# Value products of an attention layer: three terms of rounded parts replaced by plain fp32 products, stages in a new order

## The chip, the cores and the metric

The kernel runs on one core of one Trainium2 chip. The metric is the device time of one execution in microseconds (us); lower is better. Five engines run their own instruction streams and meet only at semaphores: TensorE (PE in the profile, its weight loads PEld), VectorE (DVE), ScalarE (ACT), GpSimd (POOL) and SyncE (SP), which here only issues transfers.

## The reference

Two layers over a batch of 8 sequences of 128 tokens and 256 channels, fp32 in and out.

Layer 0 is an RWKV block (layer norm, token shift, five mixed inputs, a decayed state scan of 8 channels per head, group norm, gate, output projection, feed-forward). Its result of one sequence, taken as 128 channels x 256 positions, is `z` of layer 1; `u` is the context of that sequence. Layer 1 is an attention of 16 heads of width 64, with one pair of weights for positions 0 to 127 and another for 128 to 255:

```
h = Wqkv_i @ z[:, chunk i] + Winj_i @ u[:, chunk i]      # 3072 x 128 per chunk
q, k, v = split(h, 3);  rq = q + bias
prob = softmax(rq.T @ k / 8);  out = v @ prob.T
y = Wo @ out + bo + z;  z_out = (y - mean) * rsqrt(var + 1e-5)
```

## The kernel before

**Steps and sections.** The work is a software pipeline over the batch. One step handles the attention of sequence `b`, the back half (BACK) of the RWKV block of sequence `b+1` and the front half (FRONT) of `b+2`, so that three sequences are in flight. Ahead of the steps, section `pro0` runs FRONT for sequence 0 and `pro1` FRONT for 1 and BACK for 0. Then come the steps: `first` (b=0), `loop` (b=1 to 5, a hardware loop), `pre` (b=6, no FRONT), `last` (b=7, attention only) and a tail.

**A step.** It goes over 8 pairs of heads, p = 0 to 7. On TensorE pair p does: `scores` of p (`scores`, L1169), the stages of phase `a`, `project` for pair p+1 (q and k, L1139), `turn` (transposes of the probabilities of p-1, L1182), the stages of phase `b`, `attend` of p-2 (L1194), the stages of phase `c`. The other engines have lists of their own (SLOTS, L82). Which RWKV or value stages stand in a phase is written out by hand in SCHEDULE (L69); what runs in `pro0` and `pro1` in BEFORE (L74). All engines follow the same order of stages, each doing its part: in `attT`, for example, TensorE transposes, ScalarE applies the affine, VectorE the gate.

**Scratch banks.** Stages with a product use two PSUM banks in turn, in the order of the stages (`scratch_plan`, L94). TensorE waits in `scratch` (L1017) until the use two before has been read.

**Value stages.** V00, V01, V10 and V11 (half `oh` of the heads, chunk `lt`) make v for a 128 x 512 block each. A value stage multiplies rounded parts in the type fp32r: `zu_hi` is z and u rounded, `zu_lo` what is left, `wv_hi` and `wv_lo` the same for the weights. The terms are hi*hi, hi*lo and lo*hi for z and for u: 6 products of 512 columns (L1163 to L1166). ScalarE copies the bank to `v1_sb` (L627).

**Splits.** Stage `split` makes `zu_hi` on ScalarE (L644, L646) and `zu_lo` on GpSimd (L456), once in a step, right after the first q and k of the step. The weights are split once, in `pro1`: they land in the buffers `prob` and `probT` and are rounded by `hi0`, `hi1` on ScalarE (L690) and subtracted by `lo0`, `lo1` on VectorE (L1006); no engine may use `prob` before.

**Other products.** q and k are plain fp32 products (L1151, L1152: 8 products of 128 columns for a pair, which the profile shows as 16 instructions, as it shows two for every fp32 product). The scores are fp32r products.

**Fillers.** In `pro0` and `pro1` TensorE runs pairs of instructions on a constant (L1286) ahead of stages; FILL (L81) counts them, 150 products in all, 300 instructions.

**SyncE's queue.** In each step of the loop it is: store of the result of b-1 (waits until VectorE has copied it, `OT'`), load of u, load of x (waits on `xhat` and `takex` of GpSimd).

Of the kernel before, what the change touches and what calls it, by code (L numbers as in the profile page):

```python
# [1356 lines left out]
```

## Time and profile before

| | |
|---|---|
| median of 3 runs | 574.4 us (573.14 to 574.79) |
| the profiled execution | 573.96 us, its span 571.0 us |
| granted TensorE clock, mean | 0.996 of full speed |
| TensorE busy | 545.7 us, 96% of the span |
| VectorE, ScalarE, GpSimd busy | 381.1, 363.6, 224.2 us |
| one step of the loop | 64.2 to 64.3 us |

The span begins with the first instruction and ends with the last; the run's own time lies 2.96 us above it. Matmul instructions overlap at their ends, so that the row of one instruction shows a longer duration than the distance to the next: the distance of two starts is what an instruction takes of TensorE's time.

### The profile page before, as it was taken

The page shows a single profiled execution, that of the slowest core. Times are in us where ns is not written, and L with a number is a line of the kernel's source. Part 1 is how long each engine was busy: PE and PEld are TensorE (multiplying, and loading weights), DVE is VectorE, ACT ScalarE, POOL GpSimd, SP SyncE. Part 2 cuts the span into 40 slices and gives each one's busy share as a digit, 9 for nine tenths or more (in the row PEclk, how much of TensorE's full clock was granted, in tenths as well). Part 3 has the DMA queues.
Part 4 walks back from the last instruction along what each step waited for, and adds up shares of the span by engine and source line. Part 5 has one row for each costly group of instructions (what it writes and reads, how often), then busy time and mean ns, then how long its engine had stood idle before and what let it go on. Part 6 is the DMA issues. An engine that isn't in the chain of part 4 may idle for free.

```text
span 571.0 us, 12783 instructions
## 1 busy us (share of the span) xinstructions
PE 545.7 (96%) x4492; PEld 457.5 (80%) x4492; DVE 381.1 (67%) x899; ACT 363.6 (64%) x1108; POOL 224.2 (39%) x255
## 2 busy tenths in 40 slices
PE   8999979999999999999999999999999999999985
PEld 7888877887888797887888797887888787878763
DVE  3576876686668666786668666786668567644552
ACT  1314247884678647884678647884678657866791
POOL 2453553343533453343533453343533452221220
PEclk9999999999999999999999999999999999999998
DMA  6740000000000000000000000000000000000000
GB/s 212 308 190 10 2 2 1 1 21 2 1 2 2 28 0 0 0 0 28 0 0 0 28 0 0 0 0 28 0 0 0 20 1 2 1 11 0 2 2 18
DMA packets 6077, 13.11 MB, mean 23 GB/s; under 512 B 992, under 2 KB 4640, under 8 KB 5280
## 3 DMA queue, kind: packets, MB, share of 16 engines
q1 hardware_dynamic: 6048, 12.72, 6.2%
q8 instruction: 19, 0.31, 0.2%
q14 instruction: 10, 0.08, 0.0%
HBM read 11.67 MB, written 1.05 MB: 22 GB/s over the span
## 4 chain that ended last, share of the span: by engine, by line
PE 80%; DVE 7%; ACT 6%; POOL 2%; issue 2%; DMA 2%; SPq 1%; POOLq 0%; DVEq 0%; ACTq 0%
PE s_ps L1177 9%; PE qk_ps L1151 9%; PE o_ps L1202 9%; PE qk_ps L1152 9%; PE t_ps L1190 8%; PE scr L1165 6%; PE scr L1033 5%; PE o_ps L1286 5%; PE scr L1211 4%; PE scr L1026 4%; PE scr L1101 3%; ACT prob L599 2%; DMA x_sb<-in_x 2%; PE scr L1063 2%; PE scr L1039 1%
## 5 line engine op out<-in xcount | busy, mean ns | idle before, releaser
L599 ACT ACTIVATE prob<-s_ps,nmax 128x256 f32<-128x256 f32 x256 | 119.4, 478 | 35.1 <-DVE nmax L874 35.0
L874 DVE TENSOR_REDUCE nmax<-s_ps 128x2 f32<-128x512 f32 x128 | 82.4, 685 | 40.8 <-PE s_ps L1177 40.8
L1151 PE MATMUL qk_ps<-z_sb,wqk_sb 128*128 128x128 f32 x512 | 101.8, 281 | 0.0
L1152 PE MATMUL qk_ps<-u_sb,wqk_sb 128*128 128x128 f32 x512 | 99.0, 275 | 0.0
L467 POOL TENSOR_TENSOR prob<-prob,rden 128x512 f32<-128x512 f32 x64 | 66.6, 1040 | 77.3 <-DVE rden L882 77.3
L426 POOL TENSOR_TENSOR chain<-states,kr_sb 128x512 f32<-128x512 f32 x32 | 42.3, 1325 | 116.7 <-DVE states L789 116.7
L1151 PEld LDWEIGHTS qk_ps<-z_sb,wqk_sb 128*128 128x128 f32 x512 | 77.7, 191 | 3.8
L1152 PEld LDWEIGHTS qk_ps<-u_sb,wqk_sb 128*128 128x128 f32 x512 | 77.7, 192 | 0.0
L608 ACT ACTIVATE prob<-prob,rden 128x256 f32<-128x256 f32 x128 | 58.2, 505 | 26.8 <-DVE rden L882 26.8
L1202 PE MATMUL o_ps<-probT,v_sb 128*64 128x256 f32 x512 | 69.4, 391 | 0.7 <-ACT attnT L621 0.4
L1190 PE MATMUL t_ps<-ident,prob 128*128 128x128 f32 x512 | 66.8, 274 | 2.5 <-ACT probT L614 2.0
L591 ACT ACTIVATE q_hi<-qk_ps,cst 128x256 fp32r<-128x256 f32 x64 | 30.3, 474 | 59.0 <-PE qk_ps L1152 59.0
L1190 PEld LDWEIGHTS t_ps<-ident,prob 128*128 128x128 f32 x512 | 57.8, 141 | 6.4 <-POOL prob L467 3.0
L449 POOL TENSOR_TENSOR hrstd<-hve,minus_half 128x32 f32<-128x32 f32 x8 | 43.5, 5435 | 35.9 <-DVE hve L817 35.9
L867 DVE SCALAR_TENSOR_TENSOR q_lo<-qk_ps,cst,q_hi 128x256 fp32r<-128x256 f32 x64 | 30.7, 480 | 40.1 <-ACT k_hi L592 39.9
L599 ACT ACTIVATION_READ_ACCUMULATOR prob<-s_ps,nmax 128x1 f32 x256 | 53.9, 210 | 0.0
L1202 PEld LDWEIGHTS o_ps<-probT,v_sb 128*64 128x64 f32 x512 | 31.5, 136 | 23.0 <-issue 10.0
L878 DVE COPY probT<-t_ps 128x512 f32<-128x512 f32 x64 | 42.7, 668 | 9.6 <-PE t_ps L1190 9.6
L614 ACT ACTIVATE probT<-t_ps 128x512 f32<-128x512 f32 x64 | 37.5, 586 | 13.9 <-PE t_ps L1190 13.9
L1177 PE MATMUL s_ps<-k_hi,q_hi 64*128 64x256 f32 x256 | 43.0, 330 | 3.1 <-DVE k_lo L869 2.7
L1177 PEld LDWEIGHTS s_ps<-k_hi,q_hi 64*128 64x128 f32 x256 | 24.5, 184 | 23.5 <-issue 10.7
L1286 PE MATMUL o_ps<-ident 128*128 128x128 f32 x300 | 39.4, 286 | 2.1 <-POOL ident L501 2.1
(141 smaller groups left out, 1075.2 us busy)
## 6 DMA issues: line engine op xcount, KB each, us to landing
l0w_sb<-in_l0w SPq DMA_DIRECT2D x2, 1024.0 KB, 6.6
wqk_sb<-in_wqkv SPq DMA_DIRECT2D x1, 2048.0 KB, 8.8
wqk_sb<-in_winj SPq DMA_DIRECT2D x1, 2048.0 KB, 13.2
x_sb<-in_x SPq DMA_DIRECT2D x8, 128.0 KB, 2.2
u_in<-in_ctx_in SPq DMA_DIRECT2D x8, 128.0 KB, 2.1
prob<-in_wqkv SPq DMA_DIRECT2D x1, 1024.0 KB, 16.0
probT<-in_winj SPq DMA_DIRECT2D x1, 1024.0 KB, 17.1
out_z<-o_sb SPq DMA_DIRECT2D x8, 128.0 KB, 1.7
```

The source lines that it names most:

```text
L449: pool.tensor_tensor(hrstd[:, :], hve[:, :], minus_half[:, :], ALU.pow).then_inc(hrstd_s, 1)
L467: pool.tensor_tensor(x, x, r, ALU.mult).then_inc(norm_s[h], 1)
L599: last = act.activation(prob[:, par, h, it, :], s_ps[h][:, it, :], ACT.Exp, bias=nmax[:, par, h, it:it + 1], accum_out=prob_sum[:, par, h, ...
L608: last = act.activation(prob[:, p % 2, h, it, :], prob[:, p % 2, h, it, :], ACT.Copy, scale=rden[:, p % 2, h, it:it + 1])
L874: dve.tensor_reduce(nmax[:, p % 2, h, :], s_ps[h][:, :, :], AX.X, ALU.max, negate=True).then_inc(max_s, 1)
L878: dve.tensor_copy(probT[:, p % 2, 1, :, :], t_ps[1][:, :, :]).then_inc(probT_s[1], 1)
L1151: pe.matmul(dst, wqk_sb[:, 0, lt, o], z_sb[:, lt * P:(lt + 1) * P], start=True, stop=False)
L1152: last = pe.matmul(dst, wqk_sb[:, 1, lt, o], u_sb[:, lt * P:(lt + 1) * P], start=False, stop=True)
L1177: last = pe.matmul(s_ps[h][:, it, :], q[rows, p % 2, it * P:(it + 1) * P], k[rows, p % 2, :], start=(i == 0), stop=(i == 2))
L1190: last = pe.transpose(t_ps[h][:, jt, it * P:(it + 1) * P], prob[:, p % 2, h, it, jt * P:(jt + 1) * P], ident[:, :])
L1202: last = pe.matmul(o_ps[h * DH:(h + 1) * DH, :], v1_sb[:, jt, p, h * DH:(h + 1) * DH], probT[:, p % 2, h, jt, :], start=(jt == 0), stop=(j ...
L1286: pe.matmul(o_ps[:, 0:P], ident[:, :], ident[:, :], start=True, stop=True)
```

## The change

The value stages multiply z_sb and u_sb with the weights as they were loaded, as plain fp32 products: 2 products of 512 columns in place of 6. The stage `split`, the weight splits and their semaphores go, and the weights land in a buffer of their own. SCHEDULE, BEFORE, FILL (140 products in all, 280 instructions) and three of the lists in SLOTS are new.

```diff
-SCHEDULE = {(0, 'start'): ['ln1', 'split', 'xhat', 'red'], (0, 'a'): ['yh', 'xT'], (0, 'c'): ["Y'", 'V00', 'mixin'], (1, 'a'): ['hrstd', 'mix0'], (1, 'b'): ['mix1', 'V01'], (1, 'c'): ['attT'], (2, 'a'): ['mix2'], (2, 'b'): ["YT'", 'dec1'], (3, 'a'): ['wo', 'xhat2', 'dec2', "yst'"], (3, 'c'): ['x2T', 'kr', "yn'", 'V10', 'vg'], (4, 'a'): ['V11', 'vr0', 'takex', 'scan0'], (5, 'a'): ['vr1', 'scan1'], (5, 'b'): ['vr2'], (6, 'a'): ['scan2'], (7, 'a'): ['vr3', 'scan3', 'kkrr'], (7, 'c'): ["OT'", 'ffn']}
+SCHEDULE = {(0, 'start'): ['ln1', 'red', 'xhat'], (0, 'a'): ['yh', 'xT'], (0, 'b'): ["Y'"], (0, 'c'): ['V00', 'mixin'], (1, 'a'): ['mix0', 'hrstd', 'mix1'], (1, 'b'): ['attT'], (1, 'c'): ['V01'], (2, 'a'): ['mix2'], (2, 'b'): ['dec1', "YT'", "yst'"], (3, 'a'): ['wo', 'xhat2'], (3, 'b'): ['dec2', 'kr', 'vg'], (3, 'c'): ['x2T', 'V10'], (4, 'a'): ['V11', 'vr0', 'scan0'], (4, 'b'): ["yn'"], (5, 'a'): ['vr1', 'scan1'], (6, 'a'): ['vr2', 'scan2'], (6, 'b'): ['takex'], (7, 'a'): ['vr3', 'scan3', 'kkrr'], (7, 'b'): ["OT'"], (7, 'c'): ['ffn']}
-BEFORE = {... 'pro1': ['ln1', 'xhat', 'red', 'yh', 'xT', 'hi0', 'lo0', 'mixin', 'mix0', 'hrstd', 'mix1', 'attT', 'mix2', 'dec1', 'wo', 'dec2', 'xhat2', 'kr', 'x2T', 'vg', 'vr0', 'vr1', 'takex', 'scan0', 'scan1', 'hi1', 'kkrr', 'vr2', 'scan2', 'vr3', 'ffn', 'scan3', 'lo1']}
+BEFORE = {... 'pro1': ['red', 'ln1', 'xhat', 'yh', 'xT', 'mixin', 'mix0', 'hrstd', 'mix1', 'attT', 'mix2', 'dec1', 'wo', 'xhat2', 'dec2', 'kr', 'x2T', 'takex', 'vg', 'vr0', 'scan0', 'vr1', 'scan1', 'kkrr', 'vr2', 'vr3', 'scan2', 'ffn', 'scan3']}
-SLOTS = {... 'act': ['exp0', 'qk', 'exp1', 'a', 'norm', 'b', 'turned', 'c', 'attended'], 'dve': ['max0', 'max1', 'a', 'qk', 'sums', 'b', 'turned', 'c'], 'pool': ['a', 'c', 'norm', 'b'], ... 'act0': ['turned', 'attend6', 'qk', 'start', 'attend7'], ...}
+SLOTS = {... 'act': ['exp0', 'qk', 'exp1', 'a', 'b', 'turned', 'norm', 'c', 'attended'], 'dve': ['max0', 'max1', 'a', 'qk', 'b', 'sums', 'turned', 'c'], 'pool': ['a', 'norm', 'c', 'b'], ... 'act0': ['attend6', 'turned', 'qk', 'start', 'attend7'], ...}
-            sp.dma_start(wv_in[0], wqkv[:, :, 2 * HD:3 * HD]).then_inc(in_wv0, 16)
-            sp.dma_start(wv_in[1], winj[:, :, 2 * HD:3 * HD]).then_inc(in_wv1, 16)
+            sp.dma_start(wv_sb[:, 0, :, :], wqkv[:, :, 2 * HD:3 * HD]).then_inc(in_wv0, 16)
+            sp.dma_start(wv_sb[:, 1, :, :], winj[:, :, 2 * HD:3 * HD]).then_inc(in_wv1, 16)
-                if name == "split":
-                    pool.wait_ge(zu_hi_s, b + 1)
-                    for n, src in enumerate((z_sb, u_sb)):
-                        last = pool.tensor_tensor(zu_lo[:, n, :], src[:, :], zu_hi[:, n, :], ALU.subtract)
-                    last.then_inc(zu_lo_s, 1)
-                if name == "split":
-                    act.wait_ge(z_s, b + 1)
-                    act.activation(zu_hi[:, 0, :], z_sb[:, :], ACT.Copy)
-                    act.wait_ge(u_s, b + 1)
-                    act.activation(zu_hi[:, 1, :], u_sb[:, :], ACT.Copy).then_inc(zu_hi_s, 1)
-                    act.activation(wv_hi[:, n, :, :], wv_in[n], ACT.Copy).then_inc(wv_hi_s, 1)
-                    dve.tensor_tensor(wv_lo[:, n, :, :], wv_in[n], wv_hi[:, n, :, :], ALU.subtract).then_inc(wv_lo_s, 1)
                 if name == "V00":
-                    pe.wait_ge(zu_lo_s, b + 1)
+                    pe.wait_ge(z_s, b + 1)
+                    pe.wait_ge(u_s, b + 1)
                     if section == "first":
-                        pe.wait_ge(wv_lo_s, 2)
+                        pe.wait_ge(in_wv0, 16)
+                        pe.wait_ge(in_wv1, 16)
-                terms = [(n, x, w) for n in range(2) for x, w in ((zu_hi, wv_hi), (zu_hi, wv_lo), (zu_lo, wv_hi))]
-                for i, (n, x, w) in enumerate(terms):
-                    last = pe.matmul(ps[:, :], x[:, n, lt * P:(lt + 1) * P], w[:, n, lt, o], start=(i == 0),
-                                     stop=(i == len(terms) - 1))
+                for n, x in enumerate((z_sb, u_sb)):
+                    last = pe.matmul(ps[:, :], x[:, lt * P:(lt + 1) * P], wv_sb[:, n, lt, o], start=(n == 0), stop=(n == 1))
```

FILL ahead of the last stages of `pro1`, in products: before `hi1` 5, `vr2` 0, `scan2` 7, `vr3` 5, `ffn` 0, `scan3` 11, `lo1` 4; after `kkrr` 1, `vr2` 3, `vr3` 1, `scan2` 2, `ffn` 1, `scan3` 10. Ahead of `vr0` 5 before and 4 after, ahead of `scan0` 2 and 2. Between `mix0` and `wo`: before `mix1` 4, `attT` 4, `mix2` 4; after `mix1` 4, `attT` 6, `mix2` 2, `dec1` 3.

## Rows read from the trace of the kernel before

**Rows 1.** Busy time by stretch, two of the five loop steps: length, engines, clock.
```profile
142.40:206.68 64.28, 63.27 (x526) 52.73 (x525) 46.48 (x113) 44.69 (x138) 27.36 (x31) 1.00 0.03 7
335.19:399.51 64.32, 63.25 (x525) 52.73 (x525) 46.49 (x113) 44.68 (x138) 27.38 (x31) 1.00 0.02 6
```
**Rows 2.** TensorE in order of time, one loop step: start, us, instructions, idle before.
```profile
280.18 0.44 PE L1039 MATMUL scr<-ident,att 128*128 128x128 f32 x2 [0.74 <-DVE x L753]
...
289.85 0.39 PE L1151 MATMUL qk_ps<-z_sb,wqk_sb 128*128 128x128 f32 x2
290.07 0.39 PE L1152 MATMUL qk_ps<-u_sb,wqk_sb 128*128 128x128 f32 x2
...
295.53 0.39 PE L1165 MATMUL scr<-wv_hi,zu_lo 128*128 128x512 f32 x1
295.76 0.39 PE L1165 MATMUL scr<-wv_hi,zu_hi 128*128 128x512 f32 x1
...
296.46 1.03 PE L1026 MATMUL scr<-l0w_sb,x 128*128 128x256 f32 x4
297.33 1.05 PE L1033 MATMUL scr<-x,l0w_sb 128*128 128x128 f32 x8
...
327.94 0.39 PE L1177 MATMUL s_ps<-k_hi,q_hi 64*128 64x256 f32 x2 [0.22 <-DVE k_lo L869]
```
**Rows 3.** The chain that ended last: start, us, what; V00, V10, V11 of step 1; V01 of step 6.
```profile
142.40 1.40 PE scr L1165 x6
...
166.72 1.41 PE scr L1165 x6
...
170.79 1.59 PE scr L1165 x6
...
469.00 1.41 PE scr L1165 x6
```
**Rows 4.** VectorE in order of time, the end of the prologue.
```profile
65.19 0.42 DVE L861 SCALAR_TENSOR_TENSOR z_sb<-rtanh,x 128x256 f32<-128x256 f32 x1
65.53 1.23 DVE L789 TENSOR_TENSOR_SCAN states<-w_rep,chain 128x516 f32<-128x516 f32 x1
66.67 2.27 DVE L1006 TENSOR_TENSOR wv_lo<-probT,wv_hi 128x2048 fp32r<-128x2048 f32 x1
```
**Rows 5.** GpSimd in order of time, the same stretch.
```profile
63.51 1.19 POOL L426 TENSOR_TENSOR chain<-states,kr_sb 128x512 f32<-128x512 f32 x1 [1.17 <-DVE states L789]
...
66.83 3.15 POOL L426 TENSOR_TENSOR chain<-states,kr_sb 128x512 f32<-128x512 f32 x1 [2.14 <-DVE states L789]
```
**Rows 6.** The chain, the end of the prologue up to the first scores.
```profile
60.71 2.68 PE o_ps L1286 x24
63.39 0.44 PE scr L1101 x4
...
71.60 0.34 DVE k_lo L869
```
**Rows 7.** TensorE in order of time: end of the prologue, steps 0 and 6.
```profile
64.53 3.51 PE L1286 MATMUL o_ps<-ident 128*128 128x128 f32 x30
...
67.88 0.39 PE L1151 MATMUL qk_ps<-z_sb,wqk_sb 128*128 128x128 f32 x2
...
71.99 0.39 PE L1177 MATMUL s_ps<-k_hi,q_hi 64*128 64x256 f32 x2 [1.16 <-DVE k_lo L869]
...
79.07 1.16 PE L1052 MATMUL scr<-xin,w_sb 128*128 128x128 f32 x8 [1.88 <-DVE xin L744]
...
87.87 0.41 PE L1039 MATMUL scr<-ident,att 128*128 128x128 f32 x2 [0.79 <-DVE x L753]
...
467.91 1.09 PE L1190 MATMUL t_ps<-ident,prob 128*128 128x128 f32 x8 [0.46 <-POOL prob L467]
```
**Rows 8.** ScalarE in order of time, pairs 3 and 4 of a loop step.
```profile
363.50 2.20 ACT L568 ACTIVATE chain<-v_sb 128x512 f32<-128x512 f32 x4
...
367.42 0.48 ACT L591 ACTIVATE q_hi<-qk_ps,cst 128x256 fp32r<-128x256 f32 x1 [0.54 <-PE qk_ps L1152]
```

More of the change, by code:

```diff
@@ L70 @@
 ORDER = [name for p in range(NP) for phase in ("start", "a", "b", "c")
          for name in SCHEDULE.get((p, phase), [])]
-BEFORE = {'pro0': ['ln1', 'xhat', 'xT', 'mixin', 'mix0', 'takex', 'mix1', 'mix2', 'dec1', 'dec2', 'kr', 'vg', 'vr0', 'scan0', 'vr1', 'scan1', 'vr2', 'vr3', 'scan2', 'scan3'], 'pro1': ['ln1', 'xhat', 'red', 'yh', 'xT', 'hi0', 'lo0', 'mixin', 'mix0', 'hrstd', 'mix1', 'attT', 'mix2', 'dec1', 'wo', 'dec2', 'xhat2', 'kr', 'x2T', 'vg', 'vr0', 'vr1', 'takex', 'scan0', 'scan1', 'hi1', 'kkrr', 'vr2', 'scan2', 'vr3', 'ffn', 'scan3', 'lo1']}
+BEFORE = {'pro0': ['ln1', 'xhat', 'xT', 'mixin', 'mix0', 'mix1', 'mix2', 'takex', 'dec1', 'dec2', 'kr', 'vg', 'vr0', 'scan0', 'vr1', 'vr2', 'scan1', 'vr3', 'scan2', 'scan3'], 'pro1': ['red', 'ln1', 'xhat', 'yh', 'xT', 'mixin', 'mix0', 'hrstd', 'mix1', 'attT', 'mix2', 'dec1', 'wo', 'xhat2', 'dec2', 'kr', 'x2T', 'takex', 'vg', 'vr0', 'scan0', 'vr1', 'scan1', 'kkrr', 'vr2', 'vr3', 'scan2', 'ffn', 'scan3']}
@@ L75 @@
 HOLDS = {
-    "pro0": FRONT, "pro1": FRONT + BACK + ["hi0", "lo0", "hi1", "lo1"], "first": FRONT + BACK + L1_STAGES,
+    "pro0": FRONT, "pro1": FRONT + BACK, "first": FRONT + BACK + L1_STAGES,
     "loop": FRONT + BACK + L1_STAGES + LATE, "pre": BACK + L1_STAGES + LATE, "last": L1_STAGES + LATE, "tail": LATE,
 }
-FILL = {('pro0', 'xT'): 9, ('pro0', 'mixin'): 11, ('pro0', 'dec2'): 2, ('pro0', 'vr1'): 2, ('pro0', 'vr2'): 7, ('pro1', 'red'): 15, ('pro1', 'vr0'): 5, ('pro1', 'vr3'): 5, ('pro0', 'scan1'): 6, ('pro1', 'mix2'): 4, ('pro1', 'hi1'): 5, ('pro0', 'vr0'): 2, ('pro1', 'mixin'): 6, ('pro1', 'mix1'): 4, ('pro0', 'mix1'): 5, ('pro1', 'xT'): 11, ('pro1', 'scan3'): 11, ('pro1', 'x2T'): 1, ('pro1', 'yh'): 2, ('pro1', 'mix0'): 3, ('pro1', 'lo1'): 4, ('pro1', 'scan2'): 7, ('pro0', 'ln1'): 5, ('pro0', 'dec1'): 3, ('pro1', 'lo0'): 1, ('pro1', 'attT'): 4, ('pro0', 'scan2'): 5, ('pro1', 'scan0'): 2, ('pro0', 'scan3'): 1, ('pro0', 'vr3'): 2}
@@ L82 @@
-SLOTS = {'pe': ['scores', 'a', 'project', 'turn', 'b', 'attend', 'c'], 'act': ['exp0', 'qk', 'exp1', 'a', 'norm', 'b', 'turned', 'c', 'attended'], 'dve': ['max0', 'max1', 'a', 'qk', 'sums', 'b', 'turned', 'c'], 'pool': ['a', 'c', 'norm', 'b'], 'pe0': ['attend6', 'turn', 'project', 'start', 'attend7'], 'act0': ['turned', 'attend6', 'qk', 'start', 'attend7'], 'dve0': ['turned', 'start', 'qk']}
+FILL = {('pro0', 'xT'): 9, ('pro0', 'mixin'): 9, ('pro0', 'dec2'): 1, ('pro0', 'vr2'): 5, ('pro1', 'red'): 17, ('pro1', 'vr0'): 4, ('pro0', 'scan1'): 5, ('pro0', 'vr0'): 8, ('pro1', 'mixin'): 11, ('pro1', 'mix1'): 4, ('pro0', 'mix1'): 5, ('pro1', 'xT'): 11, ('pro1', 'scan3'): 10, ('pro1', 'mix0'): 3, ('pro1', 'scan2'): 2, ('pro0', 'ln1'): 1, ('pro0', 'dec1'): 3, ('pro1', 'attT'): 6, ('pro0', 'scan2'): 5, ('pro1', 'scan0'): 2, ('pro0', 'scan3'): 1, ('pro0', 'vr3'): 5, ('pro1', 'ln1'): 2, ('pro1', 'ffn'): 1, ('pro1', 'vr3'): 1, ('pro1', 'dec1'): 3, ('pro1', 'kkrr'): 1, ('pro1', 'mix2'): 2, ('pro1', 'vr2'): 3}
@@ L83 @@
+SLOTS = {'pe': ['scores', 'a', 'project', 'turn', 'b', 'attend', 'c'], 'act': ['exp0', 'qk', 'exp1', 'a', 'b', 'turned', 'norm', 'c', 'attended'], 'dve': ['max0', 'max1', 'a', 'qk', 'b', 'sums', 'turned', 'c'], 'pool': ['a', 'norm', 'c', 'b'], 'pe0': ['attend6', 'turn', 'project', 'start', 'attend7'], 'act0': ['attend6', 'turned', 'qk', 'start', 'attend7'], 'dve0': ['turned', 'start', 'qk']}
 SECTIONS = {
```

20 lines of the change are left out of this document (3 added, 17 removed).

## The prediction

> **What bounds the kernel now.** I read the page first: TensorE is busy 545.7 of 571.0 us, but a busy matmul row includes its overlapping tail, so that share alone proves little. The stretches by time settle it: in a loop step (64.28 us) TensorE is busy for all but 1.0 us, while VectorE has 46.5, ScalarE 44.7 and GpSimd 27.4 us of work, at full clock [rows 1]. The five loop steps take 64.23 to 64.32 us each. Then I went along TensorE in order of time and looked only at what stands in brackets, its idle time: in a loop step there are two waits, 0.74 us ahead of `attT` and 0.22 us ahead of the first scores [rows 2]. So what TensorE is given to do in a step is paid in full, and there is 0.96 us of waiting that an order of stages can win back. The prologue (the first 68 us) and the step 0 behind it are different: there chains of dependent work through VectorE and GpSimd set the end, and TensorE waits or runs fillers [rows 6, 7]. Sums are made against the profiled execution (span 571.0, run 573.96 us) and then set on the median, 574.4, 0.44 higher. A change of less than 0.3% (1.7 us) can't be told from none here.
>
> **A value stage before.** From start to start an fp32r instruction of 512 columns takes 0.23 us (295.53 to 295.76) [rows 2]; six and a small entry cost give the 1.40, 1.41 and 1.59 us that the chain shows for V00, V10 and V11, and 1.41 for V01, 5.81 us in a step [rows 3]. V11 comes right behind the scores and costs 0.18 more, the price of changing over there.
>
> **A value stage after.** No fp32 product of 512 columns is in the trace. The nearest: four instructions of 256 columns (two products) take 0.87 us (296.46 to 297.33), 0.2175 each; two of 128 columns take 0.22, 0.11 each [rows 2]. Doubling the 256-column one gives 0.435 for an instruction of 512, going on along the line from 128 to 256 gives 0.2175 + 2 x 0.1075 = 0.43. Two products are four instructions: 1.72 to 1.74 us. I take 1.72, and 0.10 more for V11, which still stands behind fp32r scores as a plain fp32 product. A step then has 4 x 1.72 + 0.10 = 6.98 us, which is 1.17 more than 5.81, or 9.4 us in 8 steps if nothing covers it. Bounds: with the changeover gone altogether 6.88 (+1.07); if an fp32 product gets the pace of the fp32r rows, 8 passes of 0.233 = 1.86 for a stage, +1.7 in a step.
>
> The Trainium skill, FP8 and Floating Point Precision, section TensorE Precision Notes, says that true fp32 is four passes through the array. By that rule, with one pass for each fp32r term, a stage goes from 6 passes to 8, a third more: an estimate of 1.87 instead of 1.40 us, against the 1.72 that the 256-column rows point to. It speaks against the change, and is the fourth case below.
>
> **What goes.** The split costs ScalarE two copies, GpSimd two subtractions, all off TensorE's path in a loop step: V00 starts several us behind them, and both engines have waits before their next urgent work. I cost their removal at nothing in the steps. Were ScalarE the bound, it would be a gain. The load into `wv_sb` is the same transfer at the same place in SyncE's queue; it lands long before step 0, so nothing for that either.
>
> **The prologue's end.** Here the removal counts. Now: z is ready at 65.61 and the last scan runs from 65.53 to 66.76; then VectorE subtracts the weights (`lo1`) until 68.94, and only behind it come the statistics of `ln1`, whose result TensorE's first scores wait for, since q_lo and k_lo are queued behind `xhat` [rows 4]. Meanwhile GpSimd's last `receive` takes 3.15 us where the one before took 1.19 [rows 5]. GpSimd's `ln1` is queued behind it, so k_lo ends at 71.94 [rows 6] and the scores start at 71.99 [rows 7]. After: between vr1 and ffn there are 8 products of fillers in place of 19; at 0.11 an instruction that is 1.8 in place of 4.2 us of TensorE, and the 24 instructions of 2.68 us ahead of vr3 sit on the chain [rows 6]. VectorE's own work (multiplications and scans) then sets the pace, and I get z at about 64.0, 1.6 earlier, and the last scan from 64.1 to 65.3. A `receive` of 1.19 ends at 66.5; from there to the end of k_lo it takes 1.96 as now (69.98 to 71.94), so the scores start at 68.5. TensorE's project comes in time: 20 filler instructions (2.2 us) in place of 30 behind ffn, and 1.8 us of project. That is 3.4 us earlier. Between mix0 and `wo` there are 15 filler products in place of 12, 0.7 us, of which I count 0.3 on the chain: I take -3.1. Bounds: -1.2 if the 3.15 us stays; -4.3 if the whole chain moves with TensorE alone.
>
> The slow `receive` [rows 5] overlaps with the subtraction of two SBUF operands on VectorE from 66.67 to 68.94 [rows 4]. The Trainium skill, GPSIMD Engine Reference, section Specifications, says that GpSimd shares its SBUF interfaces with VectorE and contends with instructions of two SBUF inputs; by it the 2 us go with `lo1`, and without it the sum would be 1.9 us higher.
>
> **Step 0.** V00's 0.32 us lies in the 1.88 us that TensorE waits for `xin` ahead of `mixin`: nothing. The wait of 0.79 us ahead of `attT` goes [rows 7], see the loop. V01, V10, V11 cost 0.85. Sum +0.1.
>
> **Five loop steps.** In pair 1 the order was V01, then `attT`; TensorE waited 0.74 us for `att` and the bank that VectorE reads for mix1 [rows 2]. Now `attT` comes first. It would have to wait longer, by V01's length, if nothing else moved. But it now takes the bank of mix0, not that of mix1, and VectorE multiplies `att` right behind mix0. Before it, TensorE has the scores, mix0, a project of 1.8 us and a turn: about 4.7 us from the start of the pair, against some 3.8 for `att`. So it doesn't wait, and V01 covers the read of mix1. The 0.22 ahead of the first scores hangs on the load of x: SyncE issues it only behind the store, the store waits for `OT'`, and that now stands one `attend` (1.0 us) earlier. So 0.22 goes as well. `takex`, on which the same load waits, moves from pair 4 to pair 6 on GpSimd; still ahead of `OT'` in pair 7, so free; it would cost its lateness directly if it came behind. Each step: +1.17 - 0.74 - 0.22 = +0.2, in five +1.0.
>
> **Moves that I cost at nothing.** `kr` and `vg` go ahead of attend 1 in pair 3, so that ScalarE's four copies of 2.20 us [rows 8] now stand ahead of its `turned` and `norm`. Queued behind: probT of pair 2, the norm of pair 3, `attended`, the exps of pair 4 and then q_hi of pair 5. TensorE's cover is attend, V10, scores, V11, vr0 and project; V10, V11 and project alone are 5.2 us, over twice the copies. `vr2` moves behind scores 6; VectorE has waits there. `YT'`, `yn'` are short.
>
> **Steps 6 and 7.** In step 6 the turn of pair 0 waits for GpSimd (0.46) [rows 7], which hides V00's 0.32. V01 costs 0.31, the others 0.54; the gate in front of max 2 is reached some 0.7 us earlier: +0.1 after all. Step 7 has no `attT` and TensorE goes from V to scores without waits: the full +1.17.
>
> **Sum.** -3.1 + 0.1 + 1.0 + 0.1 + 1.2 = -0.7: run 573.3, on the median's footing 573.7, say 573.6.
>
> **The rivals.**
> 1. *They cancel* (likeliest, 0.50): 573.6, own range 571.8 to 575.6.
> 2. *The start gives more and the loop nothing back* (0.20): scores start at 67.7 (-4.3) and the 0.2 in a loop step is hidden by small gaps between dependent instructions: -4.3 + 0.1 + 0 + 0.1 + 1.2 = -2.9, 571.5. For it: fillers lie on the chain in several places [rows 6]. Against: the project still needs z, and a step has just 1.0 us without a matmul row [rows 1].
> 3. *A new wait* (0.20), the one on the other side: ScalarE's copies [rows 8] hold back the exps of pair 4 and so q_hi of pair 5, and TensorE waits ahead of scores 5 in each of the six steps with FRONT. The most is 2.20 us a step (+13); at 0.5 it is +3.0 and 576.6. It is slower than no change from 0.4 us a step on (6 x 0.4 = 2.4, against the -0.7). Against it: the cover above, and in the present order q_hi of pair 5 waits 0.54 for TensorE [rows 8].
> 4. *Four passes at the fp32r pace* (0.08): 1.86 in place of 1.72, in 31 stages that nothing covers: +4.4, 578.0. Against: the 256-column row has 0.109 for 256 columns and pass, the fp32r one 0.117 [rows 2].
> Anything else, 0.02.
>
> **How the numbers follow.** Faster means under 572.7: 0.13 of case 1 and 0.18 of case 2, 0.31. Slower means over 576.1: 0.03 of case 1, 0.16 of 3 and all of 4, 0.27. The rest, 0.42, is within 0.3%. The range from 571.0 to 577.5 leaves out half of case 4, some of 2 and the bad end of 3: about 0.2.
>
> **What would show it.** The distance from the start of one value stage to the next stage: 1.72 (1.86 for case 4). Loop steps of 64.5, no wait ahead of `attT`, none or a small one ahead of the first scores. The first scores at 68.9, and the last `receive` of the prologue at 1.2 us. A bracket ahead of scores 4 or 5, or attend 2, is case 3. The prediction is wrong if a wait shows up in a place where I counted cover, above all ahead of `attT`, because six steps multiply it, or if the prologue's chain doesn't hang where I put it.

## The result and the profile after

| | before | after |
|---|---|---|
| median, 4 runs each | 573.88 us (573.14 to 574.79) | 568.11 us (567.79 to 568.49) |
| profiled execution, its span | 573.96, 571.0 us | 568.49, 566.8 us |
| granted TensorE clock, mean | 0.996 | 0.997 |

The estimated ratio is 0.9886, 95% interval 0.9857 to 0.9916, and that of the two medians 0.990: faster by about 1%, 5.8 us. (The 574.4 us given ahead as the time before is the median of three of these four runs.) The forecast was 573.6 (571.0 to 577.5), so the time lies below its range. Of the two profiled executions, 4.2 us of the difference is span; the other 1.3 us lies outside it (2.96 us before, 1.69 after) and is taken up at the end.

Busy time by stretch, first and third step of the loop, in answer to [rows 1]:
```profile
131.25:195.14 63.89, 63.89 (x518) 50.95 (x516) 46.04 (x112) 43.98 (x136) 25.88 (x28) 1.00 0.03 8
259.02:322.90 63.88, 63.88 (x518) 50.95 (x516) 46.05 (x112) 43.97 (x136) 25.87 (x28) 1.00 0.02 6
```
TensorE has no time without a matmul row left in a step (1.0 us before), and a step is 0.39 us shorter though its products are longer.

TensorE in order of time in that third step, in answer to [rows 2]:
```profile
278.80 0.39 PE L1125 MATMUL qk_ps<-u_sb,wqk_sb 128*128 128x128 f32 x2
279.02 1.04 PE L1163 MATMUL t_ps<-ident,prob 128*128 128x128 f32 x8
279.89 0.61 PE L1051 MATMUL scr<-x,dw_sb 128*128 128x128 f32 x4
280.34 0.38 PE L1012 MATMUL scr<-ident,y_sb 128*128 128x128 f32 x2
...
291.29 0.44 PE L1012 MATMUL scr<-ident,xhat 128*128 128x128 f32 x2
291.56 1.02 PE L1139 MATMUL scr<-wv_sb,z_sb 128*128 128x512 f32 x2
292.42 1.02 PE L1139 MATMUL scr<-wv_sb,u_sb 128*128 128x512 f32 x2
...
321.89 1.08 PE L1175 MATMUL o_ps<-probT,v_sb 128*64 128x256 f32 x8
322.90 0.39 PE L1150 MATMUL s_ps<-k_hi,q_hi 64*128 64x256 f32 x2
```
A product with 512 columns is two instructions, 0.86 us from start to start (291.56 to 292.42), so 0.43 each. The scores at 322.90 have no bracket, and there is none ahead of `attT` in pair 1 either.

The chain of work that ended last, V00, V01, V10, V11 of one step, in answer to [rows 3]:
```profile
138.50 1.72 PE scr L1139 x4
146.18 1.72 PE scr L1139 x4
163.96 1.72 PE scr L1139 x4
166.59 1.91 PE scr L1139 x4
```
The end of the prologue on VectorE, then on GpSimd, in answer to [rows 4, 5]:
```profile
63.14 1.20 DVE L838 SCALAR_TENSOR_TENSOR z_sb<-rtanh,x 128x256 f32<-128x256 f32 x1
64.27 1.22 DVE L766 TENSOR_TENSOR_SCAN states<-w_rep,chain 128x516 f32<-128x516 f32 x1
65.41 0.40 DVE L699 BATCH_NORM_STATS2 st<-x_sb 128x6 f32<-128x256 f32 x1
```
```profile
62.87 1.19 POOL L420 TENSOR_TENSOR chain<-states,kr_sb 128x512 f32<-128x512 f32 x1 [1.37 <-DVE states L766]
65.56 1.19 POOL L420 TENSOR_TENSOR chain<-states,kr_sb 128x512 f32<-128x512 f32 x1 [1.50 <-DVE states L766]
```
The chain there, and TensorE up to and behind the first scores, in answer to [rows 6, 7]:
```profile
64.34 1.15 DVE states L766
65.49 0.07 issue
65.56 1.19 POOL chain L420
...
68.37 0.34 DVE k_lo L846
```
```profile
62.14 2.39 PE L1259 MATMUL o_ps<-ident 128*128 128x128 f32 x20
64.60 0.46 PE L1124 MATMUL qk_ps<-z_sb,wqk_sb 128*128 128x128 f32 x2
...
68.75 0.39 PE L1150 MATMUL s_ps<-k_hi,q_hi 64*128 64x256 f32 x2 [1.13 <-DVE k_lo L846]
75.83 1.16 PE L1025 MATMUL scr<-xin,w_sb 128*128 128x128 f32 x8 [1.56 <-DVE xin L721]
```
The chain at the end of the prologue now runs through VectorE and GpSimd, no longer through fillers; the last `receive` takes 1.19 us in place of 3.15; the wait of 1.88 us ahead of `mixin` is 1.56 (V00's length went into it); the 0.79 ahead of step 0's `attT` is gone.

ScalarE, in answer to [rows 8]:
```profile
291.18 2.20 ACT L556 ACTIVATE chain<-v_sb 128x512 f32<-128x512 f32 x4
...
298.52 0.48 ACT L579 ACTIVATE q_hi<-qk_ps,cst 128x256 fp32r<-128x256 f32 x1 [2.16 <-PE qk_ps L1125]
```
Its q_hi of pair 5 waits 2.16 us for TensorE (0.54 before): the copies do not hold up q_hi.

**Where it came from.** The first scores of each step give its length, in us, before and after, in the profiled executions:

| | forecast | before | after | measured | measured less forecast |
|---|---|---|---|---|---|
| first scores | -3.1 | 71.99 | 68.75 | -3.24 | -0.1 |
| step 0 | +0.1 | 63.16 | 62.50 | -0.66 | -0.8 |
| steps 1 to 5 together | +1.0 | 320.97 | 319.41 | -1.56 | -2.6 |
| step 6 | +0.1 | 54.90 | 55.22 | +0.32 | +0.2 |
| step 7 to the end | +1.2 | 59.98 | 60.92 | +0.94 | -0.3 |
| span | -0.7 | 571.0 | 566.8 | -4.2 | -3.5 |

The five loop steps are not alike. Steps 1 to 4 took 64.24 to 64.33 us before and 63.88 or 63.89 after, 0.36 to 0.45 less; step 5 took 63.85 before and 63.88 after. Each of steps 1 to 4 loads an x (that of sequence b+3), step 5 has none left to load, and before it had no wait ahead of the scores that end it:
```profile
456.12 0.39 PE L1177 MATMUL s_ps<-k_hi,q_hi 64*128 64x256 f32 x2
```

The lengths of the pairs, scores to scores, in the third step of the loop show where. The experiments are read by the same table:

| kernel | 0 | 1 | 2 | 3 | 4 | 5 | 6 | 7 | step |
|---|---|---|---|---|---|---|---|---|---|
| before | 9.45 | 7.43 | 6.08 | 11.68 | 6.61 | 5.61 | 4.78 | 12.63 | 64.27 |
| after | 9.79 | 6.79 | 6.07 | 11.70 | 6.93 | 5.17 | 5.17 | 12.26 | 63.88 |
| products alone (e1) | 9.78 | 7.43 | 6.08 | 11.98 | 6.94 | 5.60 | 4.78 | 12.61 | 65.20 |
| order alone (e2) | 9.48 | 6.47 | 6.08 | 11.40 | 6.61 | 5.17 | 5.17 | 12.26 | 62.64 |
| before, pair 1 (e3) | 9.46 | 6.46 | 6.34 | 11.67 | 6.61 | 5.61 | 4.78 | 12.65 | 63.58 |
| before, pair 1 and SLOTS (e15) | 9.47 | 6.46 | 6.08 | 11.67 | 6.61 | 5.60 | 4.78 | 12.72 | 63.39 |
| after, `OT'` back (e6) | as after | | | | | | | 12.57 to 12.83 | 64.20 to 64.45 |
| after, pair 3 back (e14) | 9.79 | 6.79 | 6.06 | 11.98 | 6.94 | 5.17 | 5.17 | 12.26 | 64.16 |

### The profile page after: what moved, and what is told of

Read it like the earlier page. It is cut to its first block, busy times and chain, and to the rows that moved or that the text cites. A ratio compares the mean times of both kernels' runs of the same rounds, so it can differ in the third digit from the quotient of the medians.

```text
span 566.8 us, 12568 instructions
## 1 busy us (share of the span) xinstructions
PE 550.4 (97%) x4408; PEld 442.3 (78%) x4408; DVE 372.5 (66%) x897; ACT 354.3 (63%) x1090; POOL 209.7 (37%) x239
## 3 DMA queue, kind: packets, MB, share of 16 engines
q1 hardware_dynamic: 6048, 12.72, 6.3%
HBM read 11.67 MB, written 1.05 MB: 22 GB/s over the span
## 4 chain that ended last, share of the span: by engine, by line
PE 91%; DVE 5%; POOL 2%; ACT 1%; issue 1%; POOLq 0%; DVEq 0%; ACTq 0%
PE o_ps L1175 11%; PE qk_ps L1124 10%; PE s_ps L1150 10%; PE t_ps L1163 10%; PE qk_ps L1125 9%; PE scr L1139 9%; PE o_ps L1259 5%; PE scr L999 5%; PE scr L1006 5%; PE scr L1184 4%; PE scr L1074 3%; PE scr L1036 2%; PE scr L1012 1%; PE scr L1081 1%; PE scr L1025 1%; POOL hrstd L443 1%
## 5 line engine op out<-in xcount | busy, mean ns | idle before, releaser
L420 POOL TENSOR_TENSOR chain<-states,kr_sb 128x512 f32<-128x512 f32 x32 | 39.5, 1237 | 96.2 <-DVE states L766 96.2
L1175 PEld LDWEIGHTS o_ps<-probT,v_sb 128*64 128x64 f32 x512 | 31.0, 136 | 22.4 <-issue 11.5
L602 ACT ACTIVATE probT<-t_ps 128x512 f32<-128x512 f32 x64 | 39.4, 616 | 1.9 <-PE t_ps L1163 1.9
L766 DVE TENSOR_TENSOR_SCAN states<-w_rep,chain 128x516 f32<-128x516 f32 x32 | 40.0, 1251 | 0.9
```

Of the source, the lines that this page charges most:

```text
L1175: last = pe.matmul(o_ps[h * DH:(h + 1) * DH, :], v1_sb[:, jt, p, h * DH:(h + 1) * DH], probT[:, p % 2, h, jt, :], start=(jt == 0), stop=(j ...
```

## The experiments

The kernel before was run beside each group: 573.66, 572.99, 573.34 and 573.25 us, medians of 7 runs. A single time is that of the profiled execution.

**The two halves of the change.** e1 is the changed kernel with all tables (SCHEDULE, BEFORE, FILL, SLOTS) as before, less the stages that no longer exist; the ten filler products of hi1, lo1 and lo0 are gone with them. e2 is the kernel before with the new tables, and the splits where they fit in:
```
-'pro1': ['red', 'ln1', ..., 'xT', 'mixin', ..., 'scan1', 'kkrr', ..., 'ffn', 'scan3']
+'pro1': ['red', 'ln1', ..., 'xT', 'hi0', 'lo0', 'mixin', ..., 'scan1', 'hi1', 'kkrr', ..., 'ffn', 'scan3', 'lo1']
```


> The new products alone, in the old order: plain fp32 products, no splits, with the old SCHEDULE, SLOTS and fillers (those ahead of the removed stages dropped, 10 products). Theory 1 (TensorE pays the dearer products in full, all of the gain comes from the new order and the prologue): a value stage is 1.72 us, V11 1.91; a loop step grows from 64.28 to about 65.1, because the wait ahead of attT shrinks by what V01 grows; first scores at about 69.9 (71.99 before); span about 575.8 against 571.0. Theory 2 (what the splits cost ScalarE and GpSimd was on the path of a step): a loop step stays at 64.3 or falls, span 571 or less.

Measured: 578.1 us (577.38 to 578.31, 4 runs), ratio 1.0074 (1.0057 to 1.0091), span 576.3, first scores at 69.49. The plain products alone make the kernel slower, by 0.93 us in a loop step: 0.33, 0.30 and 0.33 in pairs 0, 3 and 4, nothing in pair 1, where V01 stands ahead of `attT` and goes into its wait. No pair got shorter, so the splits were off TensorE's path in the steps; what their removal is worth lies in the prologue. In full the steps paid 0.93 instead of the 1.24 that the products cost in the new order (below).

> The new order alone: the rounded parts and their three terms as before, with the new SCHEDULE, SLOTS and fillers; split stands behind ln1, hi0 and lo0 behind xT, hi1 ahead of kkrr, lo1 at the end as before. Theory 1: a loop step is the changed kernel's 63.88 less the 1.2 us that its products cost more, 62.7; first scores at 70.5 (lo1 and the slow receive are back); span about 559.8. Theory 2 (the order pays only together with the removal of the splits): a loop step of 63.5 or more, span 565 or more.

Measured: 562.2 us (561.64 to 562.38, 4 runs), ratio 0.9797 (0.978 to 0.9813), span 560.5, loop step 62.64. The order alone is worth 1.63 us in a step, and the plain products then take 1.24 of it back (62.64 to 63.88).

**The wait ahead of attT.** e3 is the kernel before, with pair 1 in the new order and nothing else:
```
-(1, 'a'): ['hrstd', 'mix0'], (1, 'b'): ['mix1', 'V01'], (1, 'c'): ['attT']
+(1, 'a'): ['mix0', 'hrstd', 'mix1'], (1, 'b'): ['attT'], (1, 'c'): ['V01']
```


> The kernel before with pair 1 alone in the new order: mix0, hrstd, mix1 in phase a, attT in b, V01 in c. Theory A (the wait ahead of attT costs more than its bracket of 0.74, since the start to start distances hold 1.05): pair 1 of a loop step goes from 7.43 to 6.4 us. Theory B (the bracket is the price): 6.7 us. Loop step 63.25 against 63.55.

Measured: 571.09 us, span 568.4. Pair 1 goes from 7.43 to 6.46 us, 0.97 less, though the bracket said 0.74 [rows 2]. TensorE in the kernel before, around it:
```profile
279.05 0.40 PE L1165 MATMUL scr<-wv_hi,zu_lo 128*128 128x512 f32 x1
280.18 0.44 PE L1039 MATMUL scr<-ident,att 128*128 128x128 f32 x2 [0.74 <-DVE x L753]
280.55 0.39 PE L1177 MATMUL s_ps<-k_hi,q_hi 64*128 64x256 f32 x2
```
From 279.05 the next instruction could have started after 0.23 us, at 279.28, and started at 280.18: 0.90 us. The bracket counts from the end of the row of 0.40 us, of which the next instruction would have overlapped 0.17. The rest is `attT` itself: 0.37 us from start to start where it waited, 0.31 in step 6, where the scores follow it as well and it did not wait. But pair 2 became longer here, 6.34 in place of 6.08. e15 adds the new SLOTS table to e3. Four lists differ in it, not three as said ahead: in `act0`, ScalarE's list at the start of a step, `attend6` now stands ahead of `turned`. The other three, in part:
```
-'act': [... 'a', 'norm', 'b', 'turned', 'c', ...], 'dve': [... 'qk', 'sums', 'b', 'turned', 'c'], 'pool': ['a', 'c', 'norm', 'b']
+'act': [... 'a', 'b', 'turned', 'norm', 'c', ...], 'dve': [... 'qk', 'b', 'sums', 'turned', 'c'], 'pool': ['a', 'norm', 'c', 'b']
```


> The kernel before with pair 1 alone in the new order (as in the run with pair 1 alone: pair 1 7.43 to 6.46, but pair 2 6.08 to 6.34, loop step 63.58) and besides the new SLOTS, the order of the standing work of ScalarE, VectorE and GpSimd within a pair. Theory 1: the 0.26 of pair 2 was VectorE's row sums and ScalarE's norm standing ahead of phase b, and goes with the new SLOTS: pair 2 6.08, loop step 63.3. Theory 2: SLOTS make no difference, and it is dec1 behind YT' in pair 2 that costs 0.26: pair 2 6.3, loop step 63.6.

Measured: 565.83 us, span 563.4, pair 2 at 6.08 again. So the new SLOTS table takes these 0.26 us away again. That it is `sums` and `norm` behind phase b which do it is likely but not shown, since the four lists changed together. The table also gives 0.3 us in the last stretch, from the last scores to the end: 19.90 us before and in e3, 19.56 here, 19.60 after. (With the old table this stretch took 19.90 to 19.98 us in all five kernels, with the new one 19.27 to 19.61 in all eleven.)

**OT' ahead of the turned probabilities.** e6 is the changed kernel with `OT'` back in phase c of pair 7:
```
-(7, 'b'): ["OT'"], (7, 'c'): ['ffn']
+(7, 'c'): ["OT'", 'ffn']
```


> The changed kernel with OT' back in phase c of pair 7, so that the store and the load of x behind it in SyncE's queue come one attend later. Theory 1 (the load of x sets ln1, ln1 stands ahead of q_lo and k_lo on VectorE, and that wait costs more than its bracket): a wait ahead of the first scores of a loop step returns, 0.2 in brackets, and pair 7 goes from 12.26 to 12.6. Rival (the wait went for another reason, the removal of the split): 12.3.

Measured: 569.18 us, span 567.5, pair 7 from 12.26 to between 12.57 and 12.83 in the steps that load an x, 12.22 in step 5, which loads none. The wait for x is back:
```profile
322.14 1.08 PE L1175 MATMUL o_ps<-probT,v_sb 128*64 128x256 f32 x8
323.64 0.39 PE L1150 MATMUL s_ps<-k_hi,q_hi 64*128 64x256 f32 x2 [0.41 <-DVE k_lo L846]
```
In the kernel before this bracket was 0.22 [rows 2], and pair 7 gained 0.36 to 0.42 us in steps 1 to 4 (0.37 in the third) and nothing in step 5 (12.21 before, 12.26 after). So the wait for x costs more than its bracket, and exists in four steps, not five.

**Pair 3: which move?** There V10 adds 0.30 us, and the pair grew by 0.02 only. e5 puts `kr` and `vg` back into phase c, e10 puts `dec2` back ahead of project, e14 both:
```
 after (3, 'a'): ['wo', 'xhat2'],         (3, 'b'): ['dec2', 'kr', 'vg'], (3, 'c'): ['x2T', 'V10']
 e5    (3, 'a'): ['wo', 'xhat2'],         (3, 'b'): ['dec2'],             (3, 'c'): ['x2T', 'kr', 'V10', 'vg']
 e10   (3, 'a'): ['wo', 'xhat2', 'dec2'], (3, 'b'): ['kr', 'vg'],         (3, 'c'): ['x2T', 'V10']
 e14   (3, 'a'): ['wo', 'xhat2', 'dec2'],                                 (3, 'c'): ['x2T', 'kr', 'V10', 'vg']
```


> The changed kernel with kr and vg back in phase c of pair 3 (x2T, kr, V10, vg). Theory 1 (x2T came just in time before and paid for it without a bracket; kr and vg now cover it): pair 3 of a loop step goes from 11.70 back to about 12.0, a loop step from 63.88 to 64.2. Rival (their place is worth nothing, the difference came from V10 being cheaper behind kr than thought): 11.7 as it is.

Measured: 568.51 us, span 566.8, pair 3 at 11.70, the step 63.88: no difference.

> The changed kernel with the stage dec2 alone put back from phase b of pair 3 to its place behind wo and xhat2 in phase a, ahead of project. Before, pair 3 of a loop step took 11.68 us; after, with a V10 that alone is 0.30 us longer (the step with the products alone: 11.98), it took 11.70, so the new order gives 0.28 there, and putting kr and vg back did not take it away again. Theory 1: dec2 gives it. Ahead of project it holds up the projection, so q_hi, and with it ScalarE's exponentials, and ScalarE's copy of dec2's bank comes late, on which TensorE's load of kr's first weights then waits: pair 3 goes from 11.70 back to 11.90 to 12.00, that wait is in the list of waits again with about 1.2 us over the steps, the span is 568.0 to 568.5. Theory 2: dec2's place is worth nothing, and the 0.28 comes from yst' and yn' which left these phases: pair 3 stays at 11.70 and the span at 566.8.

Measured: 567.53 us, span 565.8, pair 3 at 11.71. The theory that `dec2` alone gives it fell as well; the span is shorter only because the opening of the prologue was (below).

> The changed kernel with the whole of pair 3 put back: dec2 ahead of project and kr, vg in phase c. Putting back kr and vg alone, or dec2 alone, left pair 3 of a loop step at 11.70 us. Theory 1: it takes both. In the kernel before, ScalarE's copy of dec2's bank (w_sb) ends at 293.11, since dec2 ahead of project brings it behind four exponentials that came 0.4 us later, and kr, which takes that bank next when it stands behind x2T, can't start at 292.92: from x2T to kr it takes 0.45 us in place of 0.28. With both back the step has this again: x2T 0.45, pair 3 11.90 to 12.00, loop step 64.1 to 64.2, and against the changed kernel a span that is 1.2 to 2.0 us longer, counted from the first VectorE operation behind the first transposes (xn). Theory 2: the 0.28 comes from yst' and yn', which left pair 3's phases: pair 3 stays at 11.70, loop step 63.9.

Measured: 570.34 us, span 568.6, pair 3 at 11.98, the step 64.16. It takes both. TensorE in e14, then its row in the list of waits (what waited, for whom: us in total, times, longest):
```profile
288.72 0.44 PE L1012 MATMUL scr<-ident,xhat 128*128 128x128 f32 x2
289.17 2.05 PE L1006 MATMUL scr<-x,l0w_sb 128*128 128x128 f32 x16
```
```profile
PEld scr L1006 <- ACT w_sb L533: 1.2, 5, 0.2
```
From `x2T` to `kr` it takes 0.45 us, where after `x2T` is followed by V10 after 0.27 (291.29 to 291.56 above); ahead of e14's `kr` a weight load waits for ScalarE to have read `dec2`'s bank. The kernel before has the same 0.45 us and the same wait, 1.2 us in five, and the changed kernel has no such row:
```profile
PEld scr L1033 <- ACT w_sb L545: 1.2, 5, 0.2
```
With `dec2` behind project ScalarE has read it in time; with `kr` ahead of `x2T` it uses the other bank. Either is enough. The other 0.1 us lies at the turn: in e14 the attend follows it, 0.96 us behind its start, in the changed kernel `dec2` does, after 0.88 us.

**The end of the prologue.** Two things held up the first scores before: the subtraction `lo1`, with the `receive` beside it, and fillers on the chain [rows 4, 5, 6]. e4 is the kernel before with `lo1` earlier, between `kkrr` and `vr2`; e9 is e1 with the ten filler products kept, at other stages of the prologue:
```
 e4  -'scan1', 'hi1', 'kkrr', 'vr2', 'scan2', 'vr3', 'ffn', 'scan3', 'lo1'
     +'scan1', 'hi1', 'kkrr', 'lo1', 'vr2', 'scan2', 'vr3', 'ffn', 'scan3'
 e9  +FILL: ('pro1', 'kkrr'): 5, ('pro1', 'scan3'): 11 to 15, ('pro1', 'mixin'): 6 to 7
```

> The kernel before with lo1, the second subtraction of the weights, moved from the end of the prologue to just behind kkrr, its four fillers with it. Theory 1 (lo1 ahead of ln1 and its slowing of the last receive hold the first scores): the last receive of the prologue takes 1.2 us in place of 3.15 and the first scores start at about 70.5 in place of 71.99, less than the 2 us because the multiplications behind lo1 start later. Rival (the receive is slow for another reason): it stays over 2.5 us, and the first scores at 71.5 or later.

Measured: 573.42 us, span 571.7, first scores at 72.67, where 70.5 was expected. The last `receive` takes 1.19 us, but the subtraction takes 3.27 in its new place and holds up the multiplications and z behind it: the time only moved. GpSimd's two `receive`s there, then the subtraction:
```profile
59.34 3.35 POOL L426 TENSOR_TENSOR chain<-states,kr_sb 128x512 f32<-128x512 f32 x2 [7.13 <-DVE states L789]
```
```profile
61.56 3.27 DVE L1006 TENSOR_TENSOR wv_lo<-probT,wv_hi 128x2048 fp32r<-128x2048 f32 x1
```

> The products-only kernel with the 10 filler products of the removed stages kept (5 ahead of kkrr, 4 more ahead of scan3, 1 more ahead of mixin), so that against the kernel before only lo1 and the splits are gone. Theory 1 (it was lo1 and the slow receive): first scores at 70.1, 1.9 earlier than before. Rival (it was the fillers that set the end of the prologue): 71.5 or later.

Measured: 580.43 us, span 578.7, first scores at 71.94. GpSimd's last `receive`, then the chain that ends at the first scores:
```profile
67.25 1.19 POOL L420 TENSOR_TENSOR chain<-states,kr_sb 128x512 f32<-128x512 f32 x1 [2.15 <-DVE states L766]
```
```profile
61.13 2.68 PE o_ps L1259 x24
...
65.11 3.35 PE o_ps L1259 x30
...
70.76 0.28 ACT k_hi L580
...
71.55 0.34 DVE k_lo L846
```
With the fillers kept, the `receive` is short and it gives next to nothing: the chain goes through 54 filler instructions and the projection. And e2 has the fewer fillers with `lo1` last, and its first scores come at 71.35. The two paths were nearly tied, and both had to go.

e8 is e2 with `hi1` behind `mixin` and `lo1` on GpSimd, between `vg` and `vr0` (`pool.tensor_tensor(wv_lo[:, 1, :, :], wv_in[1], wv_hi[:, 1, :, :], ALU.subtract)`); e11 is e2 with `hi1` earlier and `lo1` on VectorE in two halves:
```
-'mixin', 'mix0', 'hrstd', 'mix1', 'attT', 'mix2', ... 'scan1', 'hi1', 'kkrr', ... 'scan3', 'lo1'
+'mixin', 'hi1', 'mix0', 'hrstd', 'mix1', 'lo1a', 'attT', 'mix2', 'lo1b', ... 'scan1', 'kkrr', ... 'scan3'
+dve.tensor_tensor(wv_lo[:, 1, t, :], wv_in[1][:, t, :], wv_hi[:, 1, t, :], ALU.subtract)   # t = 0, 1
```


> The order-only kernel with hi1 behind mixin and the second subtraction of the weights on GpSimd, behind its part of vg, where it waits for the scans. Theory 1 (lo1 at the end of the prologue and its slowing of the last receive are what the order-only kernel lost at its start): the last receive takes 1.2 us, the first scores start at 69.0 instead of 71.35, loop steps stay 62.64, the span is 558.2. Rival (GpSimd's 4 us for it collide with VectorE's multiplications and the first receive and come back): first scores at 70.5 or later.

Measured: 563.52 us (561.73 to 563.73, 4 runs), ratio 0.9813 (0.9774 to 0.9851), span 561.8, first scores at 70.87. GpSimd's subtraction and the VectorE operation that it met:
```profile
51.19 4.52 POOL L523 TENSOR_TENSOR wv_lo<-probT,wv_hi 128x2048 fp32r<-128x2048 f32 x1
```
```profile
52.55 3.44 DVE L742 TENSOR_TENSOR sx<-xn 128x256 f32<-128x256 f32 x1
```
`sx` takes 0.42 us elsewhere. It stands on the chain, so two of the three microseconds came back there. Step 0 took 64.03 us besides, 2.5 more than in e11 below, with the granted clock at 0.50 between 80 and 85 us.

> The new order with the three terms of rounded parts kept (as in the run with the order alone, span 560.5, first scores at 71.35), but hi1 earlier, behind mixin, and lo1 on VectorE in two halves of 128x1024, one behind mix1 and one behind mix2, where VectorE stood idle for 1.00 and 1.45 us. Theory 1 (two things hold up the first scores there: the last subtraction beside the last receive, and the wait makes TensorE's clock fall): with the subtraction gone from the end of the prologue the last receive takes 1.19 us again, the first scores come at 68.8 to 69.4 as in the changed kernel, the clock stays full, so pair 0 of the first step takes 8.2 to 8.6 us in place of 9.19; loop steps stay at 62.6; span 557.3 to 558.5. Theory 2 (the halves push the chain of the prologue, which runs through VectorE in that stretch, by what they take, about 2.3 us): first scores at 70.5 to 71.5, span 559.5 to 560.5.

Measured: 558.98 us (558.51 to 561.98, 4 runs), ratio 0.9764 (0.973 to 0.9797), span 557.6, first scores at 68.87, step 0 61.54 us, loop step 62.64. This version with the three terms beats both kernels, and the changed one by 9 us. The halves lie in VectorE's idle time and cost the chain nothing.

**The clock in step 0.** In e2, e3 and e8 step 0 has stretches at the lower clock. Busy time by stretch (length, TensorE, weight load, VectorE, ScalarE, GpSimd, granted clock) in e2:
```profile
65.00:70.00 5.00, 2.95 (x32) 1.87 (x30) 3.73 (x6) 1.74 (x5) 4.24 (x5) 1.00 0.01 2
70.00:75.00 5.00, 3.65 (x25) 3.45 (x26) 3.62 (x8) 1.02 (x4) 1.16 (x2) 0.71 0.00 2
75.00:80.00 5.00, 5.00 (x23) 4.58 (x23) 4.26 (x13) 2.02 (x7) 3.03 (x1) 0.60 0.00 0
```
A share of 0.71 and 0.60 is a mix of 1.2 and 2.4 GHz. Ahead of it TensorE had stood idle for 1.57 and 1.83 us. e12 is e2 with 12 and 15 filler products in these two gaps:
```
+if section == "first" and t == 1:      # in red, between its two halves; 15 more ahead of the scores of pair 0
+    for _ in range(12):
+        pe.matmul(o_ps[:, 0:P], ident[:, :], ident[:, :], start=True, stop=True)
```

> The new order with the three terms kept (span 560.5), with fillers on TensorE in its two idle stretches ahead of the first scores: 12 between the two halves of the first step's red (idle 1.57 us) and 15 ahead of the scores of pair 0 (idle 1.83 us), 0.11 us each; nothing else is changed. Theory 1: in the run with the order alone the granted clock fell to 0.71 and 0.60 in 70 to 80 us because TensorE stood idle just before, and pair 0 took 9.19 us in place of 8.17. With the fillers the clock stays at 1.00, pair 0 takes 8.2, span 559.3 to 559.8. Theory 2: the clock fell for another reason, and the fillers change nothing or push the scores: pair 0 9.2, span 560.5 to 561.

Measured: 566.22 us (563.86 to 567.52, 4 runs), ratio 0.9885 (0.9861 to 0.9909). A filler product is two instructions, 0.24 us, not 0.11: they pushed the first scores to 73.46. In the profiled execution the clock stayed full and step 0 took 61.55 us, 0.44 less than e2's 61.99. But the other three runs have a mean clock of 0.990 to 0.993 against its 0.997, and take up to 3.7 us more; where it fell in them is not on record. So keeping TensorE busy there did not settle it.

**The opening.** The first transposes of the whole program stand behind filler products, 14 of them before and 10 after (the diff's 5 to 1 for `ln1`). VectorE's first `xn`, which waits for them, came at 7.13 to 8.14 us in six kernels with 28 filler instructions (mean 7.66) and at 6.17 to 7.20 in nine with 20 (mean 6.88). e16 is e11 with `('pro0', 'xT')` at 6 in place of 9, so with 14 instructions.

> The new order with three terms and the subtraction in two halves (span 557.6, first scores at 68.87), with 6 fillers in place of 9 ahead of the very first transposes (1 more stands ahead of ln1 in both). In all runs so far xhat is ready at 5.3 us, but TensorE still runs fillers at 0.22 us an instruction, and VectorE's xn follows at 6.17 to 7.19 with 20 filler instructions and at 7.13 to 8.14 with 28. Theory 1 (the fillers hold up the first transposes): xn at 5.9 to 6.3 with 14 instructions, all that follows as much earlier, first scores at 67.6 to 68.0, span 556.3 to 556.9. Theory 2 (TensorE goes on at half pace longer, as it did less before): what is won there is lost in the products of the first ten us, first scores at 68.5 or later, span 557.3 or more.

Measured: 559.49 us (557.95 to 561.36, 4 runs), ratio 0.9748 (0.9703 to 0.9793), no different from e11: nothing gained in the time. TensorE's first rows and `xn`, before and in e16:
```profile
2.09 5.38 PE L1286 MATMUL o_ps<-ident 128*128 128x128 f32 x28 [2.09 <-POOL ident L501]
7.30 0.38 PE L1039 MATMUL scr<-ident,xhat 128*128 128x128 f32 x2
```
```profile
2.09 3.36 PE L1289 MATMUL o_ps<-ident 128*128 128x128 f32 x14 [2.09 <-POOL ident L501]
5.29 0.69 PE L1042 MATMUL scr<-ident,xhat 128*128 128x128 f32 x2
```
`xn` came at 6.02, 1.17 us earlier than in e11, and the first scores at 68.15, 0.72 earlier; the profiled execution then lost it again, since its clock was 0.58 between 75 and 80 us and 0.74 between 80 and 85, and step 0 took 64.03 us against e11's 61.54.

First scores less the time of `xn` takes the opening out, and then kernels with the same end of the prologue agree within 0.2 us, all but e16, which gave back 0.45 of its 1.17 us on the way:

| kernel | first scores less xn |
|---|---|
| before; e3; e15 | 64.26; 64.26; 64.26 |
| e4, `lo1` earlier | 64.57 |
| e2, new order with `lo1` last | 64.16 |
| e8, `lo1` on GpSimd | 63.75 |
| e9, no `lo1`, fillers kept | 63.80 |
| e1, no `lo1`, fillers gone | 61.93 |
| after; e5; e6; e10; e14 | 61.69; 61.87; 61.66; 61.66; 61.68 |
| e11, `lo1` in two halves | 61.68 |
| e16, the same with three filler products fewer than e11 at the opening | 62.13 |

So of the 3.24 us of the start 2.57 lie behind `xn`, 2.33 of them there in e1 already, by the end of the prologue alone, and 0.67 are the opening, where four filler products fewer are worth 0.78 on the mean of the kernels and one execution differs from another by up to 1 us.

## Why the prediction was wrong

**The price of the products: right, but for V11.** Forecast 1.72 for a stage and 0.10 more for V11; measured 1.72 and 1.91. A step costs 1.24 us more (e2 to after) in place of 1.17; the 0.07 is in V11. The extrapolation from 128 and 256 columns held. The Trainium skill, FP8 and Floating Point Precision, section TensorE Precision Notes, counts true fp32 as four passes; by it I had an estimate of 1.87 for a stage if a pass costs as much as an fp32r term. The rows show 0.43 us an instruction and 1.72 a stage, so rival 4 is out.

**The split: right.** In e1 no pair of a step became shorter without it by more than 0.02 us.

**The start: near in size, with one part missing.** First scores at 68.75, foreseen 68.5 to 68.9; the last `receive` at 1.19. That GpSimd shares its SBUF interfaces with VectorE (the Trainium skill, GPSIMD Engine Reference, section Specifications) agrees with these runs: 3.15 us beside the subtraction, 1.19 without it. But the 3.1 held no term for the opening (0.67), and counted the rest 0.5 too high (2.57). That the sum came within 0.14 us is luck: the two errors cancel.

**The waits of a loop step: the step that failed, first part.** The prediction put in "+1.17 - 0.74 - 0.22 = +0.2" for each step, with the two waits by their brackets. They are gone as foreseen, and were worth 0.97 and 0.37 (e3, e15 and e6): 0.38 us more than put in, in each of steps 1 to 4. In step 5 the second wait did not exist, so that the forecast counted it once too often; its "five loop steps take 64.23 to 64.32 us each" does not hold for that step, 63.85 us long from scores to scores. The bracket ahead of `attT` begins at the end of a row that the next instruction overlaps, and the instruction behind a wait takes longer itself. The rest of pair 7's 0.37 is not taken apart.

**The "moves that I cost at nothing": the second part.** They are worth 0.28 us in pair 3 (e14) and 0.05 in pairs 5 and 6. In pair 3 the move of `kr`, which is in its list, or that of `dec2`, which is not, gives the 0.28 alone. The wait of `kr` for `dec2`'s bank was there to be read: five waits of a weight load, 0.2 us each. It has no bracket in TensorE's matmul rows, which I took for the list of all waits, as the prediction says ("looked only at what stands in brackets"). "What TensorE is given to do in a step is paid in full" was true, and the 0.96 us that an order can win back was not all: e2 won 1.63.

Together: forecast +0.2, measured -0.36 to -0.45 us in steps 1 to 4 and +0.03 in step 5; that is 2.6 of the 3.5 us of span that were missed. By the parts: `attT` 1.2, the wait for x 0.4, pair 3 1.4 and pairs 5 and 6 0.25, less 0.35 for V11; they make 2.9, so some 0.3 too much is left over. Step 0 missed in the same places by 0.8: `attT` and V01 together -0.66 in place of -0.48, pair 3 +0.0 and pair 7 -0.29. Step 6 cost 0.32: V00 was paid there (pair 0 +0.31), V01 was not (pair 1 +0.01), the reverse of the forecast. V10 and V11 were paid (+0.62), pair 2 gave 0.48 back (5.47 to 4.99, in e3 too) and pair 7 0.16. That the forecast for step 6 came within 0.2 is luck in part. Step 7 paid the 1.24 of its products and got 0.30 back in the last stretch, which e15 puts down to SLOTS.

**The rivals.** Rival 2, 571.5, came nearest, with a start that gives more and a step that costs nothing. Its start (67.7) wasn't so, and its reason for the loop, small gaps that hide the 0.2, is half of it: they were waits behind overlapping ends and one on a bank, and they gave more than the products cost. Rival 3's new wait did not appear: in e5, with the copies back in their place, nothing changes.

**Outside the span.** The changed kernel's profiled execution has 1.69 us outside its span, as have e1, e2 and e11; the kernel before has 1.68 to 3.0 in its 28 runs beside the experiments, e3 2.69 and e15 2.43. It is some 0.6 us of the 5.8 by the mean of those runs. What sets it was not found.
